# Key sampling of a deformable attention layer on TensorE: operands exchanged, four column tiles, and a new place in the order of work

## What was changed

`sample()` exchanges the operands of its matmuls: the 32 columns of `samplers` are the stationary weights, put into one of four column tiles of 32, and the 128 columns of the image tile move. Four key rows go side by side, so one block of 128 PSUM columns holds 128 points by 128 channels. The samples lie turned; DVE copies them to `xs_T` (in a half of `probs` that is free then), four transposes turn them back into bank 7, and the gating reads them there. The work is split into `sample`, `turn_samples` and `project_samples`, which TensorE does behind the interpolation steps 12, 13 and 14 of the first group; DVE and ACT do their parts (`samples_T`, `key_samples`, `key_projections`, `values`) in the steps 13 to 15. DVE's `sampling_weights` goes from step 14 to step 8.

```diff
--- before.py
+++ after.py
@@ -282,6 +282,7 @@
         probsT = mem.sbuf("probsT", [C, 2, 2, GROUP_HEADS, 4, C])
         spare = probsT[:, 1, :, :, :, :].rearrange("c t h k n -> c (t h k n)").rearrange("c (k n) -> c k n", n=KEYS)
         off, cen, gel, xs = (spare[:, k, :] for k in range(4))
+        xs_T = probs[:, 1, 0:2, :].rearrange("c j n -> c (j n)")
         gate = spare[:, 4:6, :].rearrange("c k n -> c (k n)")
         hat_x = spare[:, 6:8, :].rearrange("c a n -> c (a n)").rearrange("c (k g x) -> c k g x", g=GROUPS, x=KW)
         place = mem.sbuf("place", [C, GROUPS, 2, KEYS])
@@ -378,6 +379,8 @@
         samplers_ready = mem.sem("samplers_ready")
         var_chain = mem.sem("var_chain")
         xs_in_psum = mem.sem("xs_in_psum")
+        xs_T_ready = mem.sem("xs_T_ready")
+        xs_turned = mem.sem("xs_turned")
         xs_ready = mem.sem("xs_ready")
         kv_in_psum = mem.sem("kv_in_psum")
         k_ready = mem.sem("k_ready")
@@ -625,18 +628,28 @@
                 def sample():
 
                     pe.wait_ge(samplers_ready, b + 1)
-                    for ky in range(KH):
+                    for block in range(4):
                         for t in range(WINDOW):
-                            last = pe.matmul(bank[6][:, ky * 32:(ky + 1) * 32], xT[:, first_tile(ky) + t, :], samplers[:, t, ky * 32:(ky + 1) * 32],
-                                             start=(t == 0), stop=(t == WINDOW - 1))
+                            for k in range(4):
+                                ky = 4 * block + k
+                                last = pe.matmul(bank[6][32 * k:32 * k + 32, block * C:(block + 1) * C], samplers[:, t, ky * 32:(ky + 1) * 32],
+                                                 xT[:, first_tile(ky) + t, :], start=(t == 0), stop=(t == WINDOW - 1))
                     last.then_inc(xs_in_psum, 1)
+
+                def turn_samples():
+
+                    pe.wait_ge(xs_T_ready, b + 1)
+                    for block in range(4):
+                        last = pe.transpose(bank[7][:, block * C:(block + 1) * C], xs_T[:, block * C:(block + 1) * C], sh.ident[:, :])
+                    last.then_inc(xs_turned, 1)
+
+                def project_samples():
+
                     pe.wait_ge(xs_ready, 2 * (b + 1))
                     pe.matmul(bank[7][:, 0:KEYS], wkT[:, :], xs, start=True, stop=True).then_inc(kv_in_psum, 1)
                     for t in range(2):
                         last = pe.matmul(bank[6][:, t * C:(t + 1) * C], xs[:, t * C:(t + 1) * C], wvT[:, :], start=True, stop=True)
                     last.then_inc(kv_in_psum, 1)
-                    pe.wait_ge(k_ready, b + 1)
-                    pe.wait_ge(v_ready, b + 1)
 
                 for g in range(GROUPS):
 
@@ -646,8 +659,15 @@
                         if ky + 1 < KH:
                             along_y(g, ky + 1)
                         along_x(g, ky)
+                        if g == 0 and ky == KH - 4:
+                            sample()
+                        if g == 0 and ky == KH - 3:
+                            turn_samples()
+                        if g == 0 and ky == KH - 2:
+                            project_samples()
                     if g == 0:
-                        sample()
+                        pe.wait_ge(k_ready, b + 1)
+                        pe.wait_ge(v_ready, b + 1)
                     pe.wait_ge(bias_by_dve, key_row(b, g, KH - 1) + 2)
                     pe.wait_ge(bias_by_act, key_row(b, g, KH - 1) + 2)
 
@@ -728,6 +748,11 @@
                     act.activation(probsT[:, o % 2, 1, :, 2 * half:2 * half + 2, :].rearrange("c h k n -> c h (k n)"),
                                    bank[turned_bank[1]].rearrange("c (h n) -> c h n", h=GROUP_HEADS), ACT.Copy).then_inc(pt_by_act, 1)
 
+                def values():
+
+                    act.wait_ge(kv_in_psum, b * 2 + 2)
+                    act.activation(vals[:, :, :].rearrange("c t n -> c (t n)"), bank[6][:, 0:2 * C], ACT.Copy).then_inc(v_ready, 1)
+
                 by_key = lambda ap: ap.rearrange("c k g x -> c g k x")
 
                 def sampling_step(n):
@@ -757,10 +782,9 @@
                             distance(g, ky + 2)
                         if g == 0 and ky % 2 and ky < 8:
                             sampling_step(ky // 2)
+                        if g == 0 and ky == KH - 1:
+                            values()
                     copy_bias(g, KH - 1)
-                    if g == 0:
-                        act.wait_ge(kv_in_psum, b * 2 + 2)
-                        act.activation(vals[:, :, :].rearrange("c t n -> c (t n)"), bank[6][:, 0:2 * C], ACT.Copy).then_inc(v_ready, 1)
                     for n in range(HALVES + 2):
                         if n < HALVES:
                             exps(g, n // 2, n % 2)
@@ -894,14 +918,22 @@
                     at = xraw[:, queries(o)]
                     dve.tensor_tensor(at, at, bank[mix_bank], ALU.add).then_inc(acc_done, 1)
 
+                def samples_T():
+
+                    dve.wait_ge(xs_in_psum, b + 1)
+                    dve.tensor_copy(xs_T, bank[6]).then_inc(xs_T_ready, 1)
+
                 def key_samples():
 
-                    dve.wait_ge(xs_in_psum, b + 1)
+                    dve.wait_ge(xs_turned, b + 1)
                     for g in range(GROUPS):
                         rows = slice(GC * g, GC * (g + 1))
                         dve.tensor_tensor(xs[rows, :].rearrange("c (k x) -> c k x", x=KW),
-                                          bank[6][rows, :].rearrange("c (k g x) -> c k g x", g=GROUPS, x=KW)[:, :, g, :],
+                                          bank[7][rows, :].rearrange("c (k g x) -> c k g x", g=GROUPS, x=KW)[:, :, g, :],
                                           gate[rows, g * KEYS:(g + 1) * KEYS].rearrange("c (k x) -> c k x", x=KW), ALU.mult).then_inc(xs_ready, 1)
+
+                def key_projections():
+
                     dve.wait_ge(kv_in_psum, b * 2 + 1)
                     dve.tensor_copy(keys[:, :], bank[7][:, 0:KEYS]).then_inc(k_ready, 1)
 
@@ -921,11 +953,15 @@
                             copy_bias(g, ky - 1)
                         if ky + 2 < KH and not (g and ky + 2 < SLOTS):
                             negative_hat(g, ky + 2)
+                        if g == 0 and ky == 8:
+                            sampling_weights()
+                        if g == 0 and ky == KH - 3:
+                            samples_T()
                         if g == 0 and ky == KH - 2:
-                            sampling_weights()
+                            key_samples()
+                        if g == 0 and ky == KH - 1:
+                            key_projections()
                     copy_bias(g, KH - 1)
-                    if g == 0:
-                        key_samples()
                     gated(dve, bias_by_act, key_row(b, g, KH - 1) + 2)
                     gated(dve, bias_by_dve, key_row(b, g, KH - 1) + 2)
                     for n in range(HALVES + 4):
```

## The computation

```python
xs = grid_sample(x.reshape(B * G, gc, H, W), pos[..., ::-1])     # bilinear, 256 points a group
xs = (xs * dm).reshape(B, C, 1, n)                               # gate of each key
k = conv1x1(xs, wk).reshape(B * nH, dh, n)
v = conv1x1(xs, wv).reshape(B * nH, dh, n)
attn = jnp.einsum('bcm,bcn->bmn', qf, k) * scale
bias = grid_sample(rpe_b, disp[..., ::-1]).reshape(B * nH, H * W, n)
attn = jax.nn.softmax(attn + bias, axis=2)
out = jnp.einsum('bmn,bcn->bcm', attn, v).reshape(B, C, H, W)
return conv1x1(out, wo)
```

## Where the time went without the edit

| What | Value |
|---|---|
| median of 3 runs | 7020.46 us (7015.61 to 7020.57) |
| profiled execution | 7014.48 us, span 7012.8 us |
| PE busy | 5555.8 us, 79% of the span |
| DVE, POOL, ACT busy | 4532.5, 2313.2, 2048.9 us (65%, 33%, 29%) |
| `sample()`'s 64 matmuls (L630), over 8 images | 1024 records, two a matmul |
| DVE's wait for them (L902), over 8 images | 187.6 us in 8 waits |

### One profiled run, no edit

How to read it: one execution, slowest core, us unless ns; L and a number is a source line. 1 busy time by engine, 2 the same in 40 slices (tenths; PEclk the granted TensorE clock), 3 DMA queues, 4 the chain that set the end, 5 groups by cost and what they waited for, 6 DMA issues and landing times. The chain is left out here.

```text
span 7012.8 us, 124798 instructions
## 1 busy us (share of the span) xinstructions
PE 5555.8 (79%) x48429; PEld 4237.1 (60%) x48429; DVE 4532.5 (65%) x7402; ACT 2048.9 (29%) x3947; POOL 2313.2 (33%) x1228
## 2 busy tenths in 40 slices
PE   2878787878787878337758669999969999999991
PEld 1646464646464646135647544444439999999991
DVE  5676666575757575567878659999953333455553
ACT  2555555555555555212223121111100000000000
POOL 1434343444443434336647434545520000000000
PEclk8888888888888888669889889999979999999995
DMA  3000000000000000222223110010030000000005
GB/s 123 14 26 14 26 14 26 15 25 26 14 26 14 26 14 14 70 68 78 83 66 104 30 55 24 24 48 24 36 133 0 0 0 0 0 0 0 0 0 179
DMA packets 78551, 251.91 MB, mean 36 GB/s; under 512 B 25248, under 2 KB 26528, under 8 KB 67872
## 3 DMA queue, kind: packets, MB, share of 16 engines
q1 hardware_dynamic: 78112, 246.07, 10.2%
HBM read 139.49 MB, written 67.11 MB: 29 GB/s over the span
## 5 line engine op out<-in xcount | busy, mean ns | idle before, releaser
L2141 DVE SCALAR_TENSOR_TENSOR l_state<-l_conv,l_state 128x256 f32 x500 | 292.4, 585 | 783.8 <-PE l_conv L2077 783.8
L501 POOL TENSOR_TENSOR l_probs<-l_probs,l_inv 128x1024 f32<-128x1024 f32 x256 | 495.2, 1938 | 826.0 <-DVE l_inv L883 825.6
L1843 PE MATMUL l_mix<-l_mid,l_fold 128*128 128x512 f32 x1408 | 631.0, 605 | 78.3 <-DVE l_mid L1939 78.1
L1371 PE MATMUL l_gather_ps<-l_wdiag,l_stage 128*128 128x128 f32 x4608 | 546.9, 279 | 164.3 <-DVE l_wdiag L1526 164.2
L1371 PEld LDWEIGHTS l_gather_ps<-l_wdiag,l_stage 128*128 128x128 f32 x4608 | 537.1, 195 | 208.3 <-issue 150.1
L1939 DVE SCALAR_TENSOR_TENSOR l_mid<-l_xpad,l_w,l_mid 128x1024 f32<-128x1024 f32 x448 | 635.1, 1440 | 2.3
L2077 PE MATMUL l_conv<-l_carry_hi,l_taps_lo 128*128 128x248 f32 (+2 forms) x4500 | 624.8, 284 | 0.0
L2077 PE MATMUL l_conv<-l_carry_hi,l_taps_hi 128*128 128x248 f32 (+2 forms) x4500 | 622.0, 283 | 2.8 <-DVE l_carry_hi L2107 1.9
L2077 PE MATMUL l_conv<-l_carry_lo,l_taps_hi 128*128 128x248 f32 (+2 forms) x4500 | 619.3, 282 | 0.0
L2077 PEld LDWEIGHTS l_conv<-l_carry_hi,l_taps_lo 128*128 128x128 f32 x4500 | 577.9, 190 | 0.0
L2077 PEld LDWEIGHTS l_conv<-l_carry_hi,l_taps_hi 128*128 128x128 f32 x4500 | 575.8, 189 | 3.3 <-DVE l_carry_hi L2107 2.1
(11 more groups left out here) (262 smaller groups left out, 9039.5 us busy)
## 6 DMA issues: line engine op xcount, KB each, us to landing
l_xleft<-l_xt SPq DMA_DIRECT2D x64, 283.5 KB
l_xright<-l_xt SPq DMA_DIRECT2D x64, 283.5 KB
stat_xs<-in_x SPq DMA_DIRECT2D x8, 2048.0 KB, 23.3
l_hats<-in_x SPq DMA_DIRECT2D x8, 2048.0 KB, 7.7
l_xraw<-in_x SPq DMA_DIRECT2D x8, 2048.0 KB, 7.7
after_layer<-l_xraw SPq DMA_DIRECT2D x64, 256.0 KB, 2.0
l_xblk<-after_layer SPq DMA_DIRECT2D x32, 512.0 KB, 4.6
l_xres<-after_layer SPq DMA_DIRECT2D x32, 512.0 KB, 4.4
```

Of the source, the lines that this page charges most:

```text
L501: pool.tensor_tensor(part, part, inv[:, u, cols].rearrange("c (j o) -> c j o", o=1).to_broadcast([C, 4, KEYS]), ALU.mult).then_inc(scaled_ ...
L1371: last = pe.matmul(gather_ps[u][y // 4][:, y % 4 * C:(y % 4 + 1) * C], stage[:, u, y + k // 3, :], wdiag[:, y % SLOTS, k, :], start=(k == ...
L1843: pe.matmul(bank[:, :], fold11[:, j, :], flat(mid11[:, r + j:r + j + ROWS, :]), start=(j == 0), stop=False)
```

## Measured

The kernel now needs 2.8% less time.

The changed kernel takes 6824.95 us (median of 4 runs, 6822.65 to 6827.55), the kernel before 7019.41 us (now 4 runs): a ratio of 0.9724 (0.9707 to 0.9741), 194.5 us less.

The account below looks back on a forecast made before the run. The prediction took TensorE alone to set the pace where the change acts. Per image 26 - 5.7 - 1 = 19.3 us gained, 155 us for eight: 6865 us, between 6838 and 6910.

Parts of the forecast that it names:

- 26 us an image lie bare on TensorE between the last interpolation matmul and the logits: First group, last interpolation matmul to logits: sampling leaves about 26 us an image bare on the path.
- The first step that failed: Interpolation steps taking in the sampling work: 6.7 us added, less 1 us of waits filled, so 5.7 us an image paid.
- 1 us of filled waits: Interpolation steps: 1 us of the 6.7 us of added work fills waits that the steps have anyway.
- the estimate of 33 ns a record: New sampling: four column tiles with 128 moving columns keep 33 ns a record, so 128 records take 4.2 us.
- turn and projections, put at 2.5 us: Work moved into the interpolation steps: four transposes and the projections add some 2.5 us.
- DVE's product moved to an earlier step: DVE's product of 2.28 us moves from a step with slack to one without: 1 us more an image.
- The second step that failed: Softmax stage behind the first group's sampling: the forecast sum has no term for it, so no change.
- The rival: First softmax stage, load put back beside the logits: stage returns to 68.2 us, time to 6843 us; no chance given.
- The slow case: Sampling: column tiles not side by side, 132 ns a record, clock halved, 34 us; near 7100 us; slower 0.03.

## Afterwards

### Why the time fell, and fell further than predicted

**Main cause.** The old sampling loaded 128 columns of weights, an image tile, for each 32 columns that it moved, and TensorE waited for weight loads. With the operands exchanged it loads 32 columns and moves 128. In the kernel before, a record took 112 ns while the granted clock was 1.00 and 213 ns once it had fallen to 0.50, 23.25 us an image; with the exchange 29 ns, 3.70 us. The exchange alone, left in the old place in the order, made 6856.0 us of 7019.3: 163 of the 194.5 us. That the weight columns are what counted was shown by the kernel before with its weights cut to 32 of 128 columns, and the output rows with them, and nothing else: its sampling took 4.24 us. Four column tiles side by side are the smaller part: with the four matmuls of a tile in a row the sampling took 8.06 us, alternating between tiles 3.70.

The Trainium skill, "TensorE: Matmul & The Clock Gate", section "LDWEIGHTS (loading the stationary operand)", has a load's time go with its columns and not its rows, and its formula gives some 107 ns for 128 columns and 27 ns for 32. The traces come near it at full clock: 112 ns, and 33 and 29 ns. At half clock the trace has 213 ns, which the formula has no term for; the measurement decides.

**The clock inside the sampling** made the old 23.25 us still longer. At 112 ns throughout, 128 records would have taken 14.3 us, so some 9 us were the clock's. In each of the eight images the old sampling began at a granted clock of 1.00 (2.4 GHz), fell to 0.50 (1.2 GHz) 4.4 to 4.8 us later and stayed there to its end, with TensorE shown as busy throughout. In the samplings of 3.70, 4.24 and 8.06 us the clock was 1.00; the first two were over sooner than the old one's clock fell. What lets the clock fall stays open: in the changed kernel it also falls to 0.50 for 13.7 us, but about 5 us behind the first logits.

**26 us an image lie bare on TensorE between the last interpolation matmul and the logits, said the prediction: right.** It was 26.9 us before and is 0.97 us now.

**The first step that failed: the work put into the interpolation steps was to be paid there again, 6.7 us less 1 us of filled waits, so 5.7 us; only 2.9 us were paid.** The step with the sampling grew by 3.13 us, that with the turn by 0.21, and the last step, with the projection, shrank by 0.4. Two sizes were wrong. The work was 5.5 us (3.70 of sampling, 0.66 of turning, 1.14 of projecting): the estimate of 33 ns a record was nearly right (29), but turn and projections, put at 2.5 us without rows, took 1.8. And 2.6 us of waits were filled instead of 1. The prediction had DVE's product of weights leave a step with slack; in the kernel before, TensorE waited 1.41 us there for a bias copy that stood behind this product on DVE, and with the product gone the projection took the place of the wait. Together this is 2.8 us an image.

**DVE's product moved to an earlier step: 1 us predicted, 1.6 measured.** Between the steps 8 and 12 the changed kernel loses 1.2 us in five of the first seven images, where TensorE waits 2.63 us for the row copy behind the product, and 2.7 us in the other two, in which the clock also falls to 0.50 behind that wait.

**The second step that failed: the softmax stage behind the sampling was put at nothing.** It became 2.3 us an image shorter with no instruction changed (68.19 to 65.87). The prediction showed the clock at 0.50 in the sampling and used it only for its risk, not for the work that comes next. The logits now begin at 1.00, and POOL's first scaling comes 4.49 us behind them instead of 5.73, which is about half of the gain. The rival, that the load of the next 2 MB operand had run beside the first logits before the change, fell: with that load put back beside them, at 406 GB/s, the stage stayed at 65.76 us and the time at 6826.1. The other half of the 2.3 us goes with a clock dip late in the stage that the changed kernel no longer has. In the kernel with narrow weights, images with that dip have a stage 0.8 to 0.9 us longer than images without; no run set the dip by itself.

In sum an image gained 26.0 - 2.9 - 1.6 + 2.3 = 23.8 us, where 23.8 were measured and 19.3 predicted. Two small terms that cancel are left out of this: the first interpolation steps became 0.5 us shorter and the rest of the loop 0.5 us longer, and the cause of neither was looked for.

**The spreading** by itself, with the old operands, gave 28 us (6991.2 us): the sampling still held TensorE for 22.4 us in the middle of a step, and the steps behind it began at half clock (their first matmuls took 2.09 us in place of 1.15). Its gain is the handoffs of copy, gate and projection and the higher clock at the logits. With the exchange it gives 31 us (6856.0 to 6825.0), so the two parts hardly depend on each other.

**The slow case** named in the prediction, tiles that do not overlap at a halved clock, did not come. Even with the four matmuls of each tile in a row a record took 63 ns at full clock, where the prediction's case had 132, and 264 at half clock.

### What to carry to other kernels

Where the moving side of a matmul is narrower than the stationary one, compare the weight load with the stream: make the narrow operand stationary, put several of them into column tiles, and issue the tiles in turn, not one after another. The Trainium skill, "TensorEngine Tiling (Array Packing)", section "When to Use Tiling", advises just this swap for a moving side of up to 64 columns; here it took 23.25 us to 3.70 at the cost of a copy and four transposes. Price a stretch of TensorE by its rows at the clock that it will have after the change, and count also the stretch behind it, which inherits that clock.

### What the runs showed of the hardware that was not expected

A stream of fp32 matmuls that the profile shows as 100% busy, with 128 weight columns for 32 moving ones, ran at a granted clock of 1.00 for its first 4.4 to 4.8 us and at 0.50 for the rest, in all eight images; in the middle of the interpolation steps the fall came 5.4 to 5.9 us after its start. The exchanged stream of 8.06 us, tile after tile, ran at 1.00 throughout. The shorter ones (3.70 and 4.24 us) say nothing on this. Weight loads slow with the clock as well: 112 ns against 213 ns for 128 columns.

Column tiles that share all 128 rows do overlap: 29 ns a record of 128 moving columns in turn over four tiles, 63 ns with the four matmuls of each tile in a row.
